# Work moved from VectorE to ScalarE, a plain fp32 projection, and a new order of strips, in a Mamba-2 mixer with an MLP and a feed-forward stage

**Profiler page.** The page is one execution under the profiler, slowest core; times in us unless marked ns, Lnnn a source line. Parts: engine busy times, 40 slices in busy tenths (PEclk is TensorE's granted clock), DMA queues, the critical chain, the costliest instruction groups (busy, mean ns, idle before and its releaser), DMA issues. The chain is left out here.

```text
span 3286.2 us, 46643 instructions
## 1 busy us (share of the span) xinstructions
PE 2893.6 (88%) x17254; PEld 2215.8 (67%) x17254; DVE 2002.8 (61%) x3954; ACT 1257.5 (38%) x1978; POOL 782.2 (24%) x748
## 2 busy tenths in 40 slices
PE   0588888888888888969988979999999999999999
PEld 0355555555555555558877868787878787878787
DVE  5799989999999999855666533333333333333333
ACT  0455555555555555534555422222222222222221
POOL 5033233333333333320000022222222222222222
PEclk6799989999998999989989989999999999999999
DMA  3000101010101010034211100000000000000000
GB/s 121 28 27 19 34 19 34 20 34 20 34 19 34 19 34 10 28 106 176 73 62 60 47 21 14 16 13 16 13 16 13 15 14 15 13 16 13 15 10 11
DMA packets 104860, 107.11 MB, mean 33 GB/s; under 512 B 35896, under 2 KB 98616, under 8 KB 102976
## 3 DMA queue, kind: packets, MB, share of 16 engines
q1 hardware_dynamic: 99520, 103.81, 9.7%
q10 hardware_dynamic: 5120, 0.19, 0.1%
HBM read 71.41 MB, written 40.94 MB: 34 GB/s over the span
## 5 line engine op out<-in xcount | busy, mean ns | idle before, releaser
L1575 PE MATMUL fbank<-hid,fw 128*128 128x512 f32 x4096 | 962.3, 395 | 0.0
L1575 PEld LDWEIGHTS fbank<-hid,fw 128*128 128x128 f32 x4096 | 765.7, 187 | 187.4
L1725 DVE TENSOR_TENSOR hid<-fhf,hid 128x512 fp32r<-128x512 f32 x384 | 265.4, 691 | 704.4 <-POOL hid L1682 704.4
L803 ACT ACTIVATE mh<-ebank 128x512 f32<-128x512 f32 x512 | 302.8, 601 | 587.9 <-PE ebank L658 587.1
L1682 POOL TENSOR_SCALAR hid<-fhf 128x512 fp32r<-128x512 f32 x384 | 270.6, 705 | 1044.3 <-ACT fhf L1654 760.7
L672 PE MATMUL yin<-mh,xpad 128*32 128x128 f32 x4096 | 345.6, 291 | 104.0 <-DVE mh L1094 102.9
L1094 DVE SCALAR_TENSOR_TENSOR mh<-mh,gm 128x512 f32<-128x512 f32 x512 | 397.0, 782 | 3.1 <-ACT mh L803 3.0
L672 PEld LDWEIGHTS yin<-mh,xpad 128*32 128x32 f32 x4096 | 198.1, 113 | 269.1 <-DVE mh L1094 146.4
L645 PE MATMUL ebank<-ah,win 128*128 128x512 f32 x640 | 246.5, 425 | 6.7 <-DVE al L988 3.6
L1042 DVE SCALAR_TENSOR_TENSOR xc<-cin,cw,xc 128x512 f32<-128x512 f32 x288 | 240.9, 837 | 0.3
L1654 ACT ACTIVATE fhf<-fbank,sh2c 128x512 f32<-128x512 f32 x128 | 88.0, 687 | 382.5 <-PE fbank L1575 382.5
(11 more groups left out here) (183 smaller groups left out, 4644.3 us busy)
## 6 DMA issues: line engine op xcount, KB each, us to landing
fx<-x_d SPq DMA_DIRECT2D x17, 512.0 KB, 3.9
xs<-in_x SPq DMA_DIRECT2D x16, 512.0 KB, 4.4
h_d<-in_h SPq DMA_DIRECT2D x16, 512.0 KB, 5.2
o_d<-o SPq DMA_DIRECT2D x16, 512.0 KB, 3.1
mo<-o_d SPq DMA_DIRECT2D x16, 512.0 KB, 3.8
mx<-in_x SPq DMA_DIRECT2D x16, 512.0 KB, 4.8
x_d<-mx SPq DMA_DIRECT2D x16, 512.0 KB, 2.8
fw<-h_d SPq DMA_DIRECT2D x2, 4096.0 KB, 14.9
```

The lines of the kernel that those rows point to most:

```text
L803: nc.scalar.activation(mh[h_mh.slot((q, i))][:].rearrange("s h t -> s (h t)"), tile(key)[:], ACT.Exp).then_inc(free(key), 1)
L1575: mm = pe.matmul(bank[banks.slot(key)][:], w[:, k, m * P:(m + 1) * P].bitcast(dt), h[:, k, :].bitcast(dt), start=(k + n == 0), stop=(k == ...
L1725: dve.tensor_tensor(hid[i % 2][1][:, m, :], hf[j % 3][:], hid[i % 2][0][:, m, :].bitcast(F32), ALU.subtract).then_inc(c_lo.sem, 1)
```

**Starting point.**

| | us |
|---|---|
| median of three runs | 3296.01 (3295.22 to 3304.86) |
| the profiled execution | 3288.03, its span 3286.2 |
| PE busy | 2893.6 (88%) |
| DVE busy | 2002.8 (61%) |
| ACT busy | 1257.5 (38%) |
| POOL busy | 782.2 (24%) |

**Reference program.**

```python
xn = layernorm(residual, ln_w, ln_b)
zxbcdt = xn @ in_proj_w                       # 256 -> 512 (z) + 768 (xBC) + 32 (dt)
dt = softplus(dt + dt_bias)
xBC = silu(causal_conv1d(xBC, conv_w, conv_b))
y = ssd_scan(xh, dt, Bm, Cm, -exp(A_log))     # 32 heads of 16, state 128
y = y + D_skip[None, None, :, None] * xh
y = y.reshape(...) * silu(z)
y = y * rsqrt(mean(square(y)) + 1e-5) * rms_w
out = y @ out_proj_w + residual
h = layernorm(out, ln_w, ln_b)
out = relu(h @ mlp_w1 + mlp_b1) @ mlp_w2 + mlp_b2 + out
```

**Patch.**

- The skip D·x is made by ACT in four passes into a new tile dx; DVE adds it to the PSUM tile in one pass of 512 columns.
- Both normalisations of the mixer go to ACT (scale rstd, bias -mean·rstd, which DVE and POOL prepare). ACT also copies dtw, dec and the transposed B out of PSUM; B's transpose gets a bank of its own in ACT's ring.
- The padded tokens are written by one DVE pass in place of two.
- The output projection multiplies yg and wout as fp32 (4 products per chunk) in place of rounded high and low parts (12 products); the two parts of yg and of wout are no longer made. It is placed one PE step later, in step 0 of the next chunk.
- The four heads of a group are every second head of eight, so that the four intra products use the four column positions.
- In the MLP the two transposes for the next block come after token tiles 1 and 2, not 0 and 1.
- In the queue of SyncE the store of o1 stands ahead of the loads of cleft.

```diff
-LAST = (CHUNKS + 2) * NG
+LAST = (CHUNKS + 1) * NG + 1
-DTW_READ_AT = 16
+DTW_READ_AT = 20
-LN_AT = (18, 20, 21, 22, 24, 26)
-LN_POW_AT = (19, 25)
+LN_AT = (17, 20, 21, 22)
+LN_POW_AT = (18, 24)
+LN_NORM_AT = (23, 30)
...
@@ set-up: output weights times rms_w
-                        last = dve.tensor_scalar(w[:, q, :], w[:, q, :], rmsw[:, q:q + 1], None, ALU.mult)
-                    last.then_inc(s_const, 1)
-                    dve.wait_ge(s_const, 2)
+                        last = dve.tensor_scalar(wout[:, q, :], w[:, q, :], rmsw[:, q:q + 1], None, ALU.mult)
+                    last.then_inc(s_split, 2)
+                    continue
...
@@ PE decay
-                          cright[q % 2][:, G4 * i:G4 * (i + 1), :].rearrange("k h t -> k (h t)"),
-                          start=True, stop=True).then_inc(full(key), 1)
+                          cright[q % 2][:, i // 2 * HQ + i % 2:(i // 2 + 1) * HQ:2, :], start=True, stop=True)\
+                    .then_inc(full(key), 1)
@@ PE intra
-                    h = G4 * i + j
-                    row = HD * 2 * (h % HQ // 2)
-                    mm = pe.matmul(yin[q % 2][row:row + 2 * HD, h // HQ, :],
-                                   xpad[q % 2][:, h // 2, h % 2, :, :].rearrange("s w d -> s (w d)"),
-                                   mh[h_mh.slot(key)][:, j, :], start=(h % 2 == 0), stop=(h % 2 == 1),
+                    row = HD * 2 * j
+                    mm = pe.matmul(yin[q % 2][row:row + 2 * HD, i // 2, :],
+                                   xpad[q % 2][:, G4 * (i // 2) + j, i % 2, :, :].rearrange("s w d -> s (w d)"),
+                                   mh[h_mh.slot(key)][:, j, :], start=(i % 2 == 0), stop=(i % 2 == 1),
                                    tile_position=(0, row))
@@ PE project
-                pe.wait_ge(c_yl.sem, c_yl.at(0, q + 1))
+                pe.wait_ge(c_yg.sem, c_yg.at(0, q + 1))
                 o = fresh(key)
                 for f in range(QI):
-                    product(o[:, 0:D], [y[:, f, :] for y in (yh, yl)], [w[:, f, :] for w in wout],
-                            f == 0, f == QI - 1)
+                    pe.matmul(o[:, 0:D], yg[:, f, :], wout[:, f, :], start=(f == 0), stop=(f == QI - 1))
...
@@ ACT
+            def normalise(j, turn):
+                dst, src = ((res[j % 3], xs), (nrm, res[j % 3]))[turn]
+                act.wait_ge(c_nmean.sem, c_nmean.at(0, 2 * j + turn + 1))
+                if turn == 0 and j >= 3:
+                    released(act, ("op", NC * (j - 2) - 1))
+                for c in range(NC):
+                    ins = nc.scalar.activation(dst[:, c, :], src[:, c, :], ACT.Identity, bias=nmean[:, c:c + 1],
+                                               scale=rstd[:, c:c + 1])
+                ins.then_inc((c_first, c_norm)[turn].sem, 1)
+            def weights_by_token(j):
...
+                nc.scalar.activation(dtw[j % 2][:].rearrange("s w c h -> s (w c h)"), tile(key)[:, 0:2 * P], ACT.Copy)
+                nc.scalar.activation(dec[j % 2][:].rearrange("n c h -> n (c h)"), tile(key)[:, 2 * P:3 * P], ACT.Copy)\
+                    .then_inc(free(key), 1)
+            def b_by_token(q):
...
+                nc.scalar.activation(bt[q % 2][:], tile(key)[:, 0:P], ACT.Copy).then_inc(free(key), 1)
+            def skip(q):
+                if q:
+                    act.wait_ge(c_yread.sem, c_yread.at(0, q))
+                for f in range(QI):
+                    ins = nc.scalar.activation(dx[:, f, :], xc[q // NC % 2][:, f, tokens(q)], ACT.Copy,
+                                               scale=dsk[:, f:f + 1])
+                ins.then_inc(c_dx.sem, 1)
             def y_out(q):
...
-                nc.scalar.activation(yh[:], yg[:], ACT.Copy).then_inc(c_yh.sem, 1)
                 nc.scalar.activation(ysq[:], yg[:], ACT.Square).then_inc(c_ysq.sem, 1)
...
+                if i == 3 and has_chunk(q - 1):
+                    skip(q - 1)
+                if i == 7 and has_chunk(q + 1):
+                    b_by_token(q + 1)
+                    if n == DTW_READ_AT:
+                        weights_by_token(j)
+                if j + 1 < BLOCKS and n in LN_NORM_AT:
+                    normalise(j + 1, LN_NORM_AT.index(n))
@@ POOL
-            def y_low(q):
-                pool.wait_ge(c_yh.sem, c_yh.at(0, q + 1))
-                pool.tensor_tensor(yl[:], yg[:], yh[:].bitcast(F32), ALU.subtract).then_inc(c_yl.sem, 1)
@@ DVE x_by_token
-                for w in range(2):
-                    dve.tensor_tensor(xpad[s][:, :, w, w, :], xt.rearrange("s (h w) d -> s h w d", w=2)[:, :, w, :],
-                                      w_[:, 0, c, w::2].unsqueeze(2).to_broadcast([P, NH // 2, HD]), ALU.mult)
+                dve.tensor_tensor(xpad[s][:].rearrange("s h w v d -> s h (w v) d")[:, :, 0::3, :],
+                                  xt.rearrange("s (h w) d -> s h w d", w=2),
+                                  w_[:, 0, c, :].rearrange("s (h w) -> s h w", w=2).unsqueeze(3)
+                                  .to_broadcast([P, NH // 2, 2, HD]), ALU.mult)
@@ DVE addends
-                for f in range(QI):
-                    ins = dve.scalar_tensor_tensor(out=yin_s[:, f, :], in0=xc[q // NC % 2][:, f, tokens(q)],
-                                                   scalar=dsk[:, f:f + 1], in1=yin[q % 2][:, f, :],
-                                                   op0=ALU.mult, op1=ALU.add)
-                ins.then_inc(c_yread.sem, 1)
+                dve.wait_ge(c_dx.sem, c_dx.at(0, q + 1))
+                dve.tensor_tensor(yin_s[:], yin[q % 2][:], dx[:], ALU.add).then_inc(c_yread.sem, 1)
@@ MLP, PE
-                        if ks[0] == 0 and c < KD and n + 1 < MLP_BLOCKS:
-                            transposes(n + 1, c)
+                        if ks[0] == 0 and 1 <= c <= KD and n + 1 < MLP_BLOCKS:
+                            transposes(n + 1, c - 1)
```

More of the change, by code:

```diff
@@ L188, in act_bank_order @@
                 yield ("in", j, QI + CONV_AT.index(n))
+            if n == DTW_AT:
+                yield ("dtw", j)
             if n in Z_AT:
                 yield ("in", j, Z_AT.index(n))
+        if i == 6 and has_chunk(q + 1):
+            yield ("bT", q + 1)
 def dve_bank_order():
@@ L197, in dve_bank_order @@
         n, j = S % SPAN, S // SPAN + 1
+        if i == 0 and has_chunk(q - 2):
+            yield ("op", q - 2)
         if i == 1 and has_off(q - 1):
@@ L205, in dve_bank_order @@
             yield ("bt", q + 1)
[L206 to L209, removed]
 FFN_SHAPES = ((KD, FF), (KD, FF), (KF, FF), (KF, FF), (KF, D))
@@ L288, in mixer @@
     win = [sb(f"win{j}", [P, KD, ZX], F32R) for j in range(2)]
-    wout = [sb(f"wout{j}", [P, QI, D], F32R) for j in range(2)]
+    wout = sb("wout", [P, QI, D])
     wdt = sb("wdt", [P, KD, NH])
@@ L316, in mixer @@
     c_yg = Count(sem, "y_gated", 0)
-    c_yh = Count(sem, "y_hi_made", 0)
-    c_yl = Count(sem, "y_lo_made", 0)
     c_ysq = Count(sem, "y_squared", 0)
+    c_dx = Count(sem, "skip_made", 0)
     c_mean = Count(sem, "square_mean_made", 0)
@@ L324, in mixer @@
     c_rstd = Count(sem, "rstd_made", 0)
+    c_nmean = Count(sem, "shift_made", 0)
+    c_first = Count(sem, "first_norm_made", 0)
     c_norm = Count(sem, "norm_made", 0)
@@ L364, in mixer @@
         splits = [(g["w_in"][:, 0:ZX].rearrange("(k p) n -> p k n", p=P), win, KD, ZX),
-                  (g["w_out"].rearrange("(k p) n -> p k n", p=P), wout, QI, D),
+                  (g["w_out"].rearrange("(k p) n -> p k n", p=P), None, QI, D),
                   (g["m1"].rearrange("(k p) n -> p k n", p=P), wm1, KD, FF),
@@ L504, in mixer @@
     rstd = sb("rstd", [P, NC])
+    mneg = sb("mneg", [P, NC])
+    nmean = sb("nmean", [P, NC])
     af = sb("af", [P, KD, HALF])
@@ L531, in mixer @@
     yoff_s = sb("yoff_s", [P, QI, P])
+    dx = sb("dx", [P, QI, P])
     yin_s = sb("yin_s", [P, QI, P])
@@ L534, in mixer @@
     ysq = sb("ysq", [P, QI, P])
-    yh = sb("yh", [P, QI, P], F32R)
-    yl = sb("yl", [P, QI, P], F32R)
     ms = sb("ms", [P, 1])
@@ L614, in _ @@
                 decay_right(NC * i + 2)
-                if i + 1 < BLOCKS:
-                    decay_left(i + 1)
-                decay_right(NC * i + 3)
                 if i:
@@ L621, in _ @@
                         .then_inc(c_stored.sem, 16)
+                if i + 1 < BLOCKS:
+                    decay_left(i + 1)
+                decay_right(NC * i + 3)
                 if i + 1 < BLOCKS:
@@ L708, in to_state @@
                 key = ("st", q)
+                released(pe, ("bT", q))
                 pe.matmul(fresh(key)[:], bt[q % 2][:], xw[q % 2][:], start=True, stop=True)\
@@ L725, in b_by_token @@
                 o = fresh(key)
-                pe.transpose(o[:, 0:P], x_[:, QI, tokens(q)], ident[:])
-                pe.matmul(o[:, P:2 * P], x_[:, QI, tokens(q)], x_[:, QI + 1, tokens(q)], start=True, stop=True)\
+                pe.matmul(o[:, 0:P], x_[:, QI, tokens(q)], x_[:, QI + 1, tokens(q)], start=True, stop=True)\
```

(60 more changed lines are left out.)

**After the run.** Change in run time: -3.4%.

The changed kernel takes 3183.46 us (median of four runs, 3180.57 to 3193.33); the kernel before took 3297.23 us beside it. The ratio is 0.9656, with a 95% interval of 0.9629 to 0.9683: 3.4% faster, 114 us by the medians.

What follows compares the result with a forecast made beforehand. The prediction took DVE to set the mixer's pace, with PE close behind. From 3296 us it took off 140 in the mixer, 27 in the MLP and 3 at the start: 3126 us, range 3070 to 3200.

Steps and rivals of the forecast that it cites:

- the two large terms of the sum: The mixer's saving, 2.2 us times 64 chunks or 140 us, and the MLP's saving, 27 us.
- DVE sets the pace and would be relieved of about 2.1 us a chunk: Mixer: DVE works 19.2 of a chunk's 20.6 us and would fall to 17.1.
- The parts that I named: DVE per chunk: normalisations 1.17 us, B copy 0.29, dtw and dec copies 0.17, skip 0.43, xpad 0.1; shift costs 0.1.
- DVE's waits would stay as they were: Mixer: DVE's waits and turns with PE stay about 1.4 us a chunk, so a chunk takes about 18.4 us.
- PE's work would fall by 1.4 us a chunk: Mixer: projection 0.9 us less, intra products in four strips 0.5 less; PE falls from 17.7 to about 16.2 us.
- the 0.9 I expected: Output projection on PE: twelve passes at 3.2 us a chunk become four fp32 products at 2.2.
- 27 us in the MLP: MLP: transposes one token tile later hide most of PE's 32.8 us wait for the normalised tile, 27 us less.
- 3 us at the start: Start of the kernel: one split fewer gives about 3 us.
- The way to slower that I named: Mixer: ACT's normalisations and skips ahead of exponents starve DVE's masking by over 2.7 us a chunk, about 3310 us; slower 0.03.

**Why the direction and the range held, and the sum did not.**

The prediction was 3126 us with a range of 3070 to 3200: faster, because DVE, 93% busy in the mixer, set the pace there. The time was 3183 us against 3297. The direction and the range held, but the two large terms of the sum were both off, in opposite directions: the mixer gave 55 us of 140, the MLP 49 of 27. That the time fell inside the range is in part luck: it lies 17 us under the upper end, and the MLP gave 22 us more than was foreseen.

The 114 us gained come from two places. The mixer gave 55, because DVE and PE had less to do: of the parts tried alone, the normalisations on ACT were worth 28 us of the kernel's time and the new order of heads 26, while the skip on ACT cost 18. The MLP gave 49, by the one line that places the transposes a token tile later; with that line put back the stage took 51 us more.

**DVE sets the pace and would be relieved of about 2.1 us a chunk: right, with an excess that was not foreseen.** In 56 of the mixer's 64 chunks, those without its start and end, DVE's busy time fell from 1054.1 to 915.6 us, 2.5 us a chunk. The parts that I named gave 2.0 of it by their rows; most of the rest is in unchanged passes of the convolution and the softplus, which became shorter for a reason that no run shows. ACT's rose from 602.3 to 710.8, 1.9 us a chunk; I had said about 2.2.

**DVE's waits would stay as they were, so that the mixer takes 2.2 us a chunk and 140 us in all less: wrong, and the step that failed.** The sum was also rounded up: the terms named add up to 2.06 us a chunk, which is 132 us and not 140. The mixer gained 55 us, and the 56 chunks 56 us, 1.0 us a chunk. DVE's idle time in them grew from 93 to 175 us and took up more than half of the 138 us that its work had lost. The largest cause found is one instruction group per block of four chunks: ACT makes the skip D·x of the third chunk behind the gates, two Silus between two table loads that hold ACT for 7.2 us, and DVE needs that skip early in the next chunk. From the second chunk's addition of the skip to the third's it took 24.0 us, as long as before the change (23.5), while the three other stretches of a block shrank by 1.1 to 1.8 us. With that one skip moved two steps earlier, to the step ahead of the gates, and no work taken from any engine, the stretch took 19.9 us, the 56 chunks 34.5 us less, and the kernel 3148.7 us. That is half of the 67 us by which those chunks had missed 2.2 us each. I had treated ACT as free because it was far from full (10.8 of 20.6 us). What counted was what stands ahead of the skip in its queue. I had also not counted that the change places the output projection and the mean of squares seven steps earlier, right behind the gating that feeds them. From 145 to 1360 us DVE now waits 37.5 us for the squares and PE 22.5 us for the gated tile; in the same window the kernel before had neither wait. No run put that back, so what it costs is open.

**A part of the change cost time.** With the skip back on DVE in four passes, and the rest of the change kept, the kernel took 3165.5 us, 18 less. The normalisations on ACT paid: with them back on DVE it took 3211.3 us, 28 more, though DVE worked 56 us more in the 56 chunks. The name of the waited-for tile was not enough to find the cure: with all skips made in step 6 of their own chunk, DVE never waited for one, and the kernel took 3207.7 us, 24 more. By the waits, ACT then emptied the input projection's banks later: PE waited 63.5 us for them in place of 28.9, and DVE 93.6 us for PE's squares in place of 37.5.

**PE's work would fall by 1.4 us a chunk: near, but not by the terms I gave.** It fell by 1.1 (986.4 to 923.4 us over 56 chunks). The projection gave 0.8 of the 0.9 I expected, 3.2 to 2.4 us a chunk. Using four column positions of PE in place of two (the four strips) gave 1.8 us a chunk in its own rows, not 0.5: 0.68 to 0.45 us for a group of four heads. Together that is 2.6 us, but PE's rows overlap: before the change they add up to 1295 us where PE is busy for 986, so what leaves the rows does not leave the busy time in full. The rows of all other products rose by only 0.1 us a chunk, at a granted clock of 0.91 in place of 0.93. With the old order of heads alone the kernel took 3209.2 us, 26 more, for 71 us more PE work in those chunks: less than a third of it counted.

**27 us in the MLP: the mechanism right, the size too small.** The stage lost 49 us. PE's idle time fell by 30 us, close to the 27; the 19 us beyond were busy time, the same products at a granted clock of 0.96 in place of 0.92. With the old order of the transposes alone the stage took 51 us more and the clock was back at 0.91, and the kernel took 3242.3 us. Here the closed gaps paid twice, as waits and as clock, and I had counted only the waits.

**3 us at the start: nothing.** With one pair of weights fewer to split into rounded high and low parts, DVE began on the MLP's weights 1.7 us earlier (59.1 us in place of 60.8), but nothing of it reached the mixer: the first intra product came 1.0 us later, at 145.3 us.

**The way to slower that I named was half right.** ACT's longer queue did delay DVE. It was not the exponents that came late (from 500 to 1000 us, masking shows no wait for them, before or after) but the skip, and it cost 0.6 us a chunk and not 2.7.

**What stays open.** With the one skip moved ahead of the gates, the mixer gains 1.6 us a chunk of the 2.2 expected. In those 56 chunks DVE and PE are then each idle about 150 of 1057 us. DVE waits most for the squares that PE sums behind the output projection (70.0 us of waits from 145 to 1360 us), the part of the change that moved seven steps earlier; PE waits for several things on ACT, DVE and POOL, none over 32 us. No run here tells which of these would have to go first. The plain fp32 projection, the single pass of the padded tokens and the new order of stores were not tried alone either.

**What to carry to other kernels.**

When work moves to an engine with room, its share of busy time says little: look at what stands ahead of the moved work in that engine's queue at the moment the result is wanted, and above all for bursts like a pair of table loads around large activations. Cut a periodic kernel at the same instruction in each period and compare period by period: one stretch that did not shrink points at the place. And expect that a PE gap that closes can be worth more than its length where the granted clock is below full: 49 us for 30 in this MLP. When a change also moves steps, count for each moved step how far it now stands behind what feeds it.

**What the runs showed of the hardware that I had not expected.**

- The granted clock repaid a closed gap: closing 30 us of PE idle time in the MLP took another 19 us off the same products (2442 and 2443 in the traces; 405.7 to 387.1 us busy, clock 0.92 to 0.96), and opening it again brought 407.6 us at 0.91.
- The same normalisation of 128x256 took 897 ns a pass on DVE with nrm as its output (400 to 1433 ns) and 406 ns with res, means from 500 to 1000 us of the kernel before, and 602 and 590 ns on ACT in the kernel after. With both put back on DVE it was 895 and 405 ns again. In the block at 705.7 us the four passes of nrm (3.35 us together) ran beside POOL's two gating passes (705.3 to 708.2 us). The Trainium skill, "SBUF — State Buffer", section "Who interferes with whom", describes a port pair that DVE and GpSimd share and that one of them holds for a whole instruction; the slow passes agree with that, but no run here separates the two engines.
- ACT pays for each pass: the skip's four passes of 128 columns took 1.28 us a chunk, where one pass of 512 columns (the exponential) takes 0.60.
